# Turning a router's matmul over: gate weights in four column strips, third norms on VectorE, routing weights carried in the slot rows of a decoder layer

**Profiler page.** One profiled execution on the slowest core, in us unless ns is written; L12 is line 12 of the kernel. 1 busy time (PEld: TensorE's weight loads), 2 busy tenths in 40 slices (PEclk: granted clock), 3 DMA queues, 4 the chain that ended last, 5 costly groups with the idle time before them and its releaser, 6 DMA issues.

```text
span 709.7 us, 16413 instructions
## 1 busy us (share of the span) xinstructions
PE 663.8 (94%) x5918; PEld 524.7 (74%) x5919; DVE 418.0 (59%) x1079; ACT 296.8 (42%) x628; POOL 244.7 (34%) x261
## 2 busy tenths in 40 slices
PE   3999999999999999997799999999999999999994
PEld 2888888855567676685576556888888888888883
DVE  4655546256676786663334883544565556654897
ACT  2444444465555556432214221332445555555321
POOL 4222224001032344313320037777236656655000
PEclk9999999999999999998899999999999999999997
DMA  8931111000301111011101019622235555553942
GB/s 293 343 135 53 50 50 74 26 3 1 124 1 61 60 60 38 25 59 60 50 11 60 0 38 329 230 103 102 64 101 162 163 157 157 163 158 109 418 191 94
DMA packets 43856, 77.61 MB, mean 109 GB/s; under 512 B 7649, under 2 KB 32033, under 8 KB 42785
## 3 DMA queue, kind: packets, MB, share of 16 engines
q1 hardware_dynamic: 35920, 57.69, 23.8%
q0 software_dynamic: 6912, 18.95, 7.5%
q10 hardware_dynamic: 976, 0.33, 0.2%
HBM read 34.86 MB, written 33.70 MB: 97 GB/s over the span
## 4 chain that ended last, share of the span: by engine, by line
PE 85%; DVE 7%; POOL 3%; issue 2%; DMA 1%; ACT 1%; ACTq 0%; DVEq 0%; POOLq 0%
PE pO L770 26%; PE pK L770 23%; PE pF L770 18%; PE pT L770 11%; PE pT L1243 3%; PE pT L977 3%; POOL ARENA L492 2%; DVE X L1736 2%; PE pT L790 1%; DMA BQK<-in_bq 1%; DVE ln_st L1294 1%; PE pT L1024 1%; DVE X L1409 0%; DVE SPLIT L1543 0%; ACT XN L546 0%
## 5 line engine op out<-in xcount | busy, mean ns | idle before, releaser
L529 POOL DMA_INDIRECT rows_y<-XN,DEST x80 | 80.4, 1004 | 71.4 <-DVE DEST L1712 64.6
L441 POOL TENSOR_SCALAR ln_ve<-ln_mv 128x4 f32<-128x4 f32 x24 | 5.7, 237 | 236.0 <-DVE ln_mv L1298 234.6
L770 PE MATMUL pK<-XN 128*128 128x128 f32 x640 | 85.2, 276 | 1.5 <-DVE XN L1698 1.5
L523 POOL DMA_INDIRECT slots_x<-XN,SLOT x64 | 64.5, 1007 | 63.5 <-DVE SLOT L1639 44.3
L770 PE MATMUL pO<-SPLIT 128*128 128x256 f32 (+2 forms) x456 | 75.0, 312 | 5.3 <-DVE SPLIT L1543 3.9
L770 PEld LDWEIGHTS pK<-XN 128*128 128x128 f32 x640 | 77.8, 192 | 2.1 <-DVE XN L1698 1.7
L770 PE MATMUL pT<-SPLIT 128*128 128x256 f32 (+1 forms) x480 | 76.0, 311 | 0.0
L770 PEld LDWEIGHTS pO<-SPLIT 128*128 128x128 f32 (+1 forms) x456 | 64.9, 192 | 12.7 <-DVE SPLIT L1543 4.5
L770 PEld LDWEIGHTS pT<-SPLIT 128*128 128x128 f32 x480 | 66.3, 193 | 10.7 <-issue 5.3
L674 ACT ACTIVATE WQO<-pK 128x512 f32<-128x512 f32 (+1 forms) x48 | 28.4, 595 | 62.7 <-PE pK L770 62.6
L770 PE MATMUL pO<-ARENA,XN 128*128 x160 | 47.9, 381 | 0.3 <-DVE XN L1703 0.3
(11 more groups left out here) (222 smaller groups left out, 1369.4 us busy)
## 6 DMA issues: line engine op xcount, KB each, us to landing
slots_x<-ARENA SPq DMA_DIRECT2D x12, 860.0 KB, 6.1
XN<-slots_x SPq DMA_DIRECT2D x80, 129.0 KB, 2.0
X<-in_x SPq DMA_DIRECT2D x8, 512.0 KB, 5.7
XN<-ARENA SPq DMA_DIRECT2D x8, 512.0 KB, 3.3
XT<-ARENA SPq DMA_DIRECT2D x8, 512.0 KB, 3.1
ARENA<-in_wgu SPq DMA_DIRECT2D x2, 2048.0 KB, 17.2
XN<-rows_y SPq DMA_DIRECT2D x4, 1024.0 KB, 8.7
ARENA<-rows_y SPq DMA_DIRECT2D x4, 1024.0 KB, 17.1
```

Of the source, the lines that this page charges most:

```text
L523: pool.indirect_dma_start(slots_x, bass.IndirectOffsetOnAxis(ap=SLOT[:, j, t:t + 1], axis=0), XN3T[:, t, :], None).then_inc(sc, 16)
L529: pool.indirect_dma_start(rows_y, bass.IndirectOffsetOnAxis(ap=DEST[:, s % 8:s % 8 + 1], axis=0), YE[:, s % 4, :], None).then_inc(ye_out[s ...
L770: return pe.matmul(out_, lhsT, rhs, start=start, stop=stop, **kw)
```

**Timings so far.**

| what | value |
|---|---|
| time, median of 3 runs | 710.27 us (709.57 to 711.14) |
| the profiled execution's own time | 711.5 us |
| its span | 709.7 us |
| busy: TensorE, VectorE, ScalarE, GpSimd | 663.8, 418.0, 296.8, 244.7 us |

**Task.**

```python
x = x + attn(_layernorm(x))                 # linear attention, 16 heads of 16, 64 random features, exp kernel
x = x + cross_attn(_layernorm(x), ctx)      # softmax over 77 context tokens, one head
x = x + ffn(_layernorm(x))

def ffn(x):                                 # 4096 tokens
    shared = silu(x @ shared_w_gate.T) * (x @ shared_w_up.T) @ shared_w_down.T      # 704 wide
    shared = shared * sigmoid(x @ shared_gate_w.T)
    probs = softmax(x @ gate_w.T)           # 16 experts
    rw, sel = top_k(probs, 2)
    rw = rw / rw.sum(axis=-1, keepdims=True)
    # each token: rw-weighted sum of its two experts, silu(g) * h @ w_down, 128 wide
    return expert_out + shared
```

**Patch.**

1. Router: the gate weights, padded from 17 to 32 columns, become the loaded operand, and the normed, transposed tokens (X3T) the moving one. Each of the chunk's four tiles goes to a strip of 32 output partitions. ScalarE copies the result (128 x 128) out of PSUM, and one transpose on TensorE brings the tokens back onto partitions. VectorE's copy of the logits moves behind the second norm.
2. The third norm of the last three chunks moves from GpSimd to VectorE.
3. The weights of the two choices ride in the slot rows (260 instead of 258 words; each scatter writes 258 of them), ScalarE scales an expert's output by the weight as it copies it out of PSUM, and the row address no longer needs a comparison. The combine becomes plain sums over a chunk; for the last three chunks GpSimd first adds the two expert rows.

The diff, cut to its core:

```diff
-XW = D + 2
-NZ = 12
+XW = D + 4
+NZ = 13
+CP = 3
+NV = 3
+EP = 32
-        GW = sb("GW", [P, KD, E + 1])
+        GW = sb("GW", [P, KD, EP])
...
         def logit_view(bank):
-            return bank[:, 0:TPC * 32].rearrange("p (j n) -> p j n", j=TPC)
+            return bank[:, P:2 * P].rearrange("p (j n) -> p j n", j=TPC)
...
# GpSimd: third_norm
                 rstd(e, 2)
+                if e >= CH - NV:
+                    return
...
+            pairs_x = slots_x.rearrange("r (q a) -> (r q) a", a=2)
             for t in range(T):
                 for j in range(2):
-                    pool.indirect_dma_start(slots_x, bass.IndirectOffsetOnAxis(ap=SLOT[:, j, t:t + 1], axis=0),
-                                            XN3T[:, t, :], None).then_inc(sc, 16)
+                    pool.indirect_dma_start(pairs_x, bass.IndirectOffsetOnAxis(ap=SLOT[:, j, t:t + 1], axis=0),
+                                            XN3T[:, t, 2 * j:2 * j + D + 2], None).then_inc(sc, 16)
...
+            for c in range(CH - CP, CH):
+                pool.wait_ge(yg_in[c], 16)
+                pool.tensor_tensor(YG[c][:, :, 0, :], YG[c][:, :, 0, :], YG[c][:, :, 1, :], ALU.add).then_inc(y_sum, 1)
...
# ScalarE
+            def copy_lt(f, bank):
+                act.wait_ge(lt_ps, f + 1)
+                wait(act, r_ps, f)
+                act.copy(LGT, bank[:, 0:P]).then_inc(lt_ev, 1)
...
                 attended_hi(c)
+                if f >= 0:
+                    copy_lt(f, pT[1])
                 if e >= 0:
                     copy_p(e)
...
             copy_x3(last - 2)
             exp_s(last - 1)
+            copy_lt(last - 2, pF[1])
             copy_p(last - 1)
...
-                act.copy(YE[:, k % 4, :], pO[k % 2][:, 0:D]).then_inc(e_yev, 1)
+                act.wait_ge(e_wgt, s + 1)
+                act.activation(YE[:, k % 4, :], pO[k % 2][:, 0:D], ACT.Copy, scale=WGT[:, k % 8:k % 8 + 1]).then_inc(e_yev, 1)
...
# TensorE
             def router(f, bank):
                 pe.wait_ge(t3_a, 2 * f + 2)
-                for j in range(TPC):
-                    for k in range(KD):
-                        last = mm(logit_view(bank)[:, j, 0:E + 1], X3T[:, k, j * P:j * P + P], GW[:, k, :],
-                                  start=(k == 0), stop=(k == KD - 1))
-                last.then_inc(r_ps, 1)
+                for k in range(KD):
+                    for j in range(TPC):
+                        last = mm(bank[EP * j:EP * j + EP, 0:P], GW[:, k, :], X3T[:, k, j * P:j * P + P],
+                                  start=(k == 0), stop=(k == KD - 1), skip_group_check=True, tile_position=(0, EP * j))
+                last.then_inc(lt_ps, 1)
+
+            def logits_t(f, bank):
+                pe.wait_ge(lt_ev, f + 1)
+                pe.transpose(bank[:, P:2 * P], LGT, IDENT[:, :]).then_inc(r_ps, 1)
...
                 if f >= 0:
-                    router(f, pK[0])
+                    router(f, pT[1])
                 if e >= 0:
                     query_out(e, 1)
                     prob_t(e)
+                if f >= 0:
+                    logits_t(f, pT[1])
...
             query_out(last - 1, 0)
             router(last - 2, pF[1])
             query_out(last - 1, 1)
+            logits_t(last - 2, pF[1])
             prob_t(last - 1)
...
# VectorE
+            def third_norm(e):
+                dve.wait_ge(t3_ps, 2 * e)
+                dve.wait_ge(xn3_save, 16 * e)
+                normalize(e, 2, lambda j: XN3C[:, j, :])
...
                 if e >= 0:
                     softmax_prob(e)
-                if f >= 0:
-                    logits(f, pK[0])
...
                 if d >= 0:
                     normalize(d, 1, lambda j: XN[:, j, :])
+                if f >= 0:
+                    logits(f, pT[1])
...
             second_residual(last - 2)
-            first_residual(last)
+            first_sum(last)
+            third_norm(last - 2)
+            first_stats(last)
             softmax_dif(last - 1)
...
             second_residual(last - 1)
+            third_norm(last - 1)
             softmax_dif(last)
...
             second_residual(last)
+            third_norm(last)
...
# VectorE, address of an expert's output rows
-                dve.scalar_tensor_tensor(DESTF[:, k:k + 1], XE[:, k % 4, D + 1:D + 2], ECODE[:, bass.ds(s, 1)], XE[:, k % 4, D:D + 1],
-                                         ALU.is_equal, ALU.add).then_inc(e_row, 1)
-                dve.wait_ge(e_row, s + 1)
-                dve.tensor_scalar(DEST[:, k:k + 1], DESTF[:, k:k + 1], YROW[:, T + k % 4:T + k % 4 + 1], None, ALU.max).then_inc(e_dest, 1)
+                head, tail = XE[:, k % 4, 0:2], XE[:, k % 4, D + 2:XW]
+                dve.tensor_tensor(WGT[:, k:k + 1], head[:, 1:2], tail[:, 1:2], ALU.add).then_inc(e_wgt, 1)
+                dve.scalar_tensor_tensor(DEST[:, k:k + 1], head[:, 0:1], tail[:, 0:1], YROW[:, T + k % 4:T + k % 4 + 1],
+                                         ALU.add, ALU.max).then_inc(e_dest, 1)
...
# VectorE, last stage
-            def combine(t):
-                dve.wait_ge(yg_in[t // TPC], 16)
-                for j in range(2):
-                    if j:
-                        dve.wait_ge(comb1, t + 1)
-                    dve.scalar_tensor_tensor(X[:, t, :], YG[t // TPC][:, t % TPC, 1 - j, :], RW[:, j, t:t + 1], X[:, t, :],
-                                             ALU.mult, ALU.add).then_inc(comb if j else comb1, 1)
-
+            def combine(c, w):
+                dve.wait_ge(yg_in[c], 16)
+                xc = X[:, TPC * c:TPC * c + TPC, :]
+                if c >= CH - CP:
+                    dve.wait_ge(y_sum, c - (CH - CP) + 1)
+                if w:
+                    dve.wait_ge(comb1, c + 1)
+                dve.tensor_tensor(xc, xc, YG[c][:, :, w, :], ALU.add).then_inc(comb1 if w == 0 and c < CH - CP else comb, 1)
+
+            sums = [(c, w) for c in range(CH) for w in range(2 if c < CH - CP else 1)]
+            share = (0, 0, 1, 1, 1, 1, 2, 1, 2, 1, 2, 1)
...
             for u in range(CB, CH):
                 for f in range(NF):
-                    first = tiles
-                    pair = max(0, min(T, 3 * (NF * (u - CB) + f) - 3) - tiles)
-                    hid_s(u, f, (lambda t=first: combine(t)) if pair else (lambda: None))
-                    for t in range(first + 1, first + pair):
-                        combine(t)
-                    tiles += pair
+                    n = share[NF * (u - CB) + f]
+                    hid_s(u, f, (lambda i=done: combine(*sums[i])) if n else (lambda: None))
+                    for i in range(done + 1, done + n):
+                        combine(*sums[i])
+                    done += n
...
-                while u == CH - 1 and tiles < T:
-                    combine(tiles)
-                    tiles += 1
-                dve.wait_ge(comb, tiles)
+                if u == CH - 1:
+                    dve.wait_ge(comb, CH)
                 shared_out(u)
```

More of the change, by code:

```diff
@@ L96, in decoder_layer @@
         LOG = sb("LOG", [P, T, E + 1])
-        RW = sb("RW", [P, 2, T])
         SIG = sb("SIG", [P, T])
@@ L100, in decoder_layer @@
         EID = sb("EID", [P, ST], I32)
-        ECODE = sb("ECODE", [P, ST])
         YROW = sb("YROW", [P, T + 4])
-        DESTF = sb("DESTF", [P, 8])
+        WGT = sb("WGT", [P, 8])
         DEST = sb("DEST", [P, 8], I32)
@@ L165, in decoder_layer @@
         WKVL = SPLIT[:, wkv0:kvn0].rearrange("p (w k n) -> p w k n", w=2, k=KD)
+        LGT = ARENA[:, 1024:1152]
         XN3C = ARENA[:, 2048:3072].rearrange("p (j d) -> p j d", j=TPC)
@@ L230, in decoder_layer @@
         XE = XN3[:, 0:4 * XW].rearrange("p (b d) -> p b d", b=4)
+        assert 4 * XW == 1040
         XET = XN3[:, 1040:1552].rearrange("p (b d) -> p b d", b=2)
@@ L299, in decoder_layer @@
         t3_ps, t3_a = sem("t3_ps"), sem("t3_a")
-        r_ps, r_ev = sem("r_ps"), sem("r_ev")
+        lt_ps, lt_ev, r_ps, r_ev = sem("lt_ps"), sem("lt_ev"), sem("r_ps"), sem("r_ev")
         rt = sem("rt")
@@ L310, in decoder_layer @@
         xe_in = [sem(f"xe_in{k}") for k in range(4)]
-        e_t, e_tev, e_w, e_gu, e_silu, e_h, e_dn, e_yev, e_row, e_dest = (
-            sem(n) for n in ("e_t", "e_tev", "e_w", "e_gu", "e_silu", "e_h", "e_dn", "e_yev", "e_row", "e_dest"))
+        e_t, e_tev, e_w, e_gu, e_silu, e_h, e_dn, e_yev, e_wgt, e_dest = (
+            sem(n) for n in ("e_t", "e_tev", "e_w", "e_gu", "e_silu", "e_h", "e_dn", "e_yev", "e_wgt", "e_dest"))
         ye_out = [sem(f"ye_out{k}") for k in range(4)]
         yg_in = [sem(f"yg_in{c}") for c in range(CH)]
-        comb1, comb = sem("comb1"), sem("comb")
+        y_sum, comb1, comb = sem("y_sum"), sem("comb1"), sem("comb")
         stored = sem("stored")
@@ L365, in _ @@
                 sp.dma_start(dst, src).then_inc(ld_late, 16)
-            sp.wait_ge(cleared, 9)
+            sp.wait_ge(cleared, 10)
             flat = slots_x.rearrange("(p r) d -> p (r d)", p=P)
@@ L378, in _ @@
```

(70 more changed lines are left out.)

**Outcome.** Faster: a run takes 2.3% less time than it did.

| kernel | median of its runs | beside the kernel before, same chips | ratio, 95% interval |
|---|---|---|---|
| changed | 693.71 us (692.84 to 694.53) | 710.34 us | 0.9766 (0.9747 to 0.9784) |

The change takes 16.6 us off. The profiled execution took 694.53 us, with a span of 692.7 us against 709.7. The four executions of the changed kernel aren't alike: two took 694.40 and 694.53 us at a mean granted clock of 0.992, two took 692.84 and 693.02 us at 0.995. The profile shows one of the longer ones.

A forecast was written before the change was run, and what follows sets the result against it. The prediction took TensorE to set the time in the attention loop, VectorE's combine at the end. Savings of 7.6 (router), 10 (norms and clock) and 4.5 us (combine) made 22, giving 688 us, between 683 and 696.

The forecast's parts named there:

- The third norm: Behind the attention loop: moving norms to VectorE shortens two TensorE waits by about 3.4 us each; with clock, 10 us saved.
- The router's own cost: In each of 8 attention-loop chunks: router falls from 1.69 to 0.6 us plus 0.15 for the transpose, saving 0.95 us.
- The step that failed: Attention loop: TensorE is busy 109.35 of 110 us, so the turned router's 7.6 us comes off the end.
- The wait for the logits copy: Behind the loop: the logits copy, now standing behind another norm, takes back about 1 us of the shortened waits.
- The end: After the experts: combine falls from 64 pieces, 29.8 us, to 13, 16 us; TensorE then sets the pace; 4.5 us saved.
- The expert phase: Expert phase: should not move, since two dependent address operations become independent on an engine that waits anyway.
- a term for clock won back: Around the long waits behind the loop: granted clock of 0.71 to 0.90 recovers with short waits, giving 4 us back.
- The rival, a slower scatter: Scatter into rows 1,040 bytes apart: taking half as long again would give about 716 us; chance of a slower kernel 0.03.

**Why the prediction held, and where its sum was off.**

Forecast were 688 us, between 683 and 696, and a gain of 22 us; measured were 693.71 us and 16.6. The main cause of the gain is the third norm of the last three chunks on VectorE. With these norms put back on GpSimd alone, the kernel took 703.29 us, so they are worth 9.6 of the 16.6 us. Plain sums in place of the weighted combine, with the weights in the slot rows, are worth 4.0 us, and the turned router 2.0 us net, each measured by undoing it alone (VectorE's copy of the logits stayed behind the norm). The executions of one kernel differ by up to 3 us, mostly together with the clock they were granted, so these figures are good to a microsecond or so. The router's and the combine's are borne out by the stretches of the traces that the change touches (1.8 and 4.1 us); the norms' stretches give more, as told below.

- **The third norm: 10 us forecast, 9.6 measured by undoing it.** The forecast was 6.8 us of shorter waits and 4 of clock, less 1 for the logits copy. Four norm pieces on GpSimd took 4.85 us while TensorE waited, up to 5.2 us at a time; on VectorE they take 1.3 to 1.4. The waits for the norm fell from 10.3 to 2.4 us, 7.9 less. The other part is the granted clock: before, it was 0.71 in the 9.4 us behind the first wait, and eight transposes took 1.97 us behind each of the two long waits; in the changed kernel it was 1.00 in the 7.0 us from 318 us on, which follow its first wait, and the transposes behind both waits, now 1.3 us or less, took 1.09. Transposes, query halves and the router behind the two long waits took 4.8 us more than at full clock (1.97 and 1.97 us against 1.09, 3.41 and 2.98 against 1.73, 1.78 against 1.69). With the norms alone back on GpSimd the stretches they stand in took 11.8 us longer, but the clock stayed full at two later places where the changed kernel's profiled execution had lost some (1.7 and 1.0 us). That is luck of the clock and hides part of the norms' worth in the 9.6. The Trainium skill, TensorE: Matmul & The Clock Gate, section "HAM oscillation — how this bites in real kernels", describes waits after which the array runs at its lower clock again; the trace agrees, with 1.97 us behind a wait of 5.2 us and 1.09 behind one of at most 1.3.
- **The router's own cost: 0.95 us a chunk forecast, 0.91 measured.** The estimate of 0.6 us from the quotient's four strips was good, the router takes 0.57; the query half behind it takes 0.1 us longer. The loop turns in 21.11 instead of 22.02 us.
- **The step that failed: that this saving, 7.6 us, comes off the end.** With the router alone put back the kernel was only 2.0 us slower: of the 7.3 us that eight routers give, 3.7 went to late logits and 1.5 to added waits for the logits copy. The forecast asked whether the copy and the transpose hide behind other work, and not who waits for the logits. In the last chunk the transpose stood behind a down product. The logits came that much later relative to TensorE's work, and behind them hung two VectorE steps, ScalarE's exponentials with a table load of 1.28 us, and the last SiLU, which TensorE needs: a wait of 1.8 us, and a low clock behind it (3.37 us for four pieces that took 1.91). With this transpose moved ahead of the down product the kernel took 690.28 us, 3.4 us less. The Trainium skill, ScalarE: Activation LUTs, section "What ACT_TABLE_LOAD costs", gives about 1283 ns for the load itself; the trace agrees, with 1.28 us. The low clock is not bound to the wait: with the norms back on GpSimd the same wait of 1.8 us was followed by full clock, and with the combine as it was by a lower clock for longer. What decides it is open.
- **The wait for the logits copy: about 1 us forecast, 1.9 measured.** The copy stands behind a norm on VectorE. The longer wait, 1.3 us, is ahead of the first gate and up product of shared chunk 0. By the code, these products no longer use the bank that the logits are copied from; the order to wait is left from the kernel before, and the transposes behind these products wait for the same copy themselves. That moving it would win up to 1.3 us is not measured. The other wait, 0.6 us, does guard the logits' bank. With the router put back these waits were 0.4 us.
- **The end: 4.5 us forecast; 4.2 in the trace, and 4.0 by undoing slot rows and combine alone.** The combine went from 64 pieces, 29.8 us, to 13 of 1.215 us, 15.8 us. TensorE's waits for the splits went from 3.9 to 1.3 us, as reckoned.
- **The expert phase: no change forecast, 1.4 us lost in the profiled execution.** The first expert products ran at a granted clock of 0.58 instead of 1.00, behind the same 2.1 us with little work on TensorE. It doesn't take the new slot rows: with those undone the first product took the same 2.08 us; with only the last transpose moved, or the router or the norms put back, it took 1.16. But each of these is one profiled execution, and the executions of the changed kernel itself differ by 1.5 us and by 0.003 in the mean granted clock, about what this loss makes; the one behind the late logits would fit as well. So the loss need not belong to a kernel at all. Which of the two the shorter executions went without isn't known, and that the moment of the lull decides is argued, not shown. The forecast had a term for clock won back and none for clock lost elsewhere.
- **The rival, a slower scatter:** not borne out. Its 64 instructions take 64.5 us busy before and after, and the stretch from the last chunks to the experts lost nothing.

The trace's account adds up: 3.3 in the loop, 6.6 and 6.0 behind the two long waits, 2.0 up to the last down products, -3.7 for the late logits and their clock, -1.4 at the experts, 4.2 at the end make 17.0 us. By causes, the 17.0 are 7.3 from the routers, 4.2 at the end, -3.7 and -1.4, and the rest, 10.6, is the norms less the waits for the logits copy (forecast 10). So the 5.1 us that are missing to the forecast's 22.1 are the late logits (3.7), the clock at the experts (1.4) and 0.3 each at the routers and the end, against 0.6 more from the norms. With only the late logits removed the kernel took 690.28 us, a gain of 20.4 us.

**What to carry to other kernels.**

When an operation is cut in two with a copy on another engine between, ask of the result as well as of the copy: follow what hangs on it, the rarely run tail ahead of the steady loop, and put the second half before any work that doesn't need it. Where the engine that sets the time waits some microseconds for another, count the wait and the slower work behind it; moving three norms of four small pieces each to a faster engine was worth more here (9.6 us) than taking a microsecond out of each turn of the busiest engine's loop (2.0 us net). Leave an allowance of a microsecond or two for the clock falling at another lull than before, look at every execution's time and clock, and don't pin such a loss on a kernel from one profile of it.

**What the runs showed of the hardware.**

- One of GpSimd's sums slowed a VectorE operation with two SBUF operands. The timeline of the changed kernel, VectorE and GpSimd:

```profile
667.92 2.88 DVE L1589 TENSOR_TENSOR SPLIT<-WQO,SPLIT 128x512 fp32r<-128x512 f32 x1
```

```profile
667.18 3.07 POOL L544 TENSOR_TENSOR ARENA<-ARENA 128x1024 f32<-128x1024 f32 x1 [1.70 <-DMA ARENA<-rows_y]
```

  The same split takes 0.68 us otherwise, and another such sum took 2.39 us. TensorE waited 0.6 us for it. In the three other kernels with these sums one split took 2.88 or 2.89 us beside one of them; in the two kernels without these sums none of these splits took over 0.69. The Trainium skill, GPSIMD Engine Reference, section "8. Key points", names contention with VectorE instructions that have two SBUF inputs; the trace agrees, with 2.88 us against 0.68.
- Scaling by a column of per-partition weights made ScalarE's copy of 128x256 out of PSUM 474 ns instead of 373, 101 ns more. It cost nothing that shows: ScalarE waits for TensorE in the expert loop, and the expert phase, from the end of the shared chunks before it to the start of the next, took 135.3 us with it and 135.5 with the plain copy. The Trainium skill, ScalarE: Activation LUTs, section "What ACT_TABLE_LOAD costs", gives about 93 ns for a pointer operand; the trace agrees to 8 ns.
- A lull of 2.1 us on TensorE, at the same code and of the same length, was followed by a granted clock of 0.58 in the changed kernel's profiled execution and 1.00 in that of the kernel before. A wait of 1.8 us at one place was followed by 0.68 in the changed kernel and 1.00 in the one with the norms back on GpSimd.
